# Attention and ternary feed-forward block: QKV weights in six loads in order of use, x added by VectorE, centred w2

**Profile.** The page is one execution under the profiler, slowest core; times in us unless marked ns, Lnnn a source line. Parts: engine busy times, 40 slices in busy tenths (PEclk is TensorE's granted clock), DMA queues, the critical chain, the costliest instruction groups (busy, mean ns, idle before and its releaser), DMA issues.

```text
span 49.5 us, 1216 instructions; the slowest of 8 cores (48.7 to 49.5 us)
## 1 busy us (share of the span) xinstructions
PE 43.7 (88%) x384; PEld 38.1 (77%) x384; DVE 35.5 (72%) x148; ACT 30.7 (62%) x101; POOL 26.5 (53%) x42
## 2 busy tenths in 40 slices
PE   0899999596999999999999999999999999999500
PEld 0899894284858998687999898989888896999300
DVE  0053967379999999999497997988984744856620
ACT  3600550727994979799999999999089107171000
POOL 4705330140499956297807987660999994040400
PEclk9999999999999999999999999999999999999998
DMA  0494799999300000000000000000000000000101
GB/s 0 112 205 98 163 293 316 285 336 337 136 2 0 0 0 13 7 0 7 0 0 0 0 13 0 0 0 0 0 0 0 13 0 0 0 0 0 53 1 52
DMA packets 1573, 3.02 MB, mean 61 GB/s; under 512 B 160, under 2 KB 1056, under 8 KB 1568
## 3 DMA queue, kind: packets, MB, share of 16 engines
q1 hardware_dynamic: 1568, 2.96, 20.6%
HBM read 2.83 MB, written 0.13 MB: 60 GB/s over the span
## 4 chain that ended last, share of the span: by engine, by line
PE 69%; DMA 14%; DVE 4%; SPq 3%; issue 3%; ACT 3%; DVEq 0%
DMA w_sb<-w_qkv 14%; PE bank L770 12%; PE bank L785 12%; PE bank L759 10%; PE bank L806 8%; PE bank L836 4%; PE bank L846 4%; PE bank L830 4%; PE bank L745 3%; PE bank L736 2%; PE bank L737 2%; PE bank L738 2%; PE bank L746 2%; PE bank L747 2%; SPq L226 2%
## 5 line engine op out<-in xcount | busy, mean ns | idle before, releaser
L273 POOL TENSOR_TENSOR probs<-probs,inv_total 128x512 f32<-128x512 f32 (+1 forms) x16 | 13.6, 865 | 9.2 <-DVE inv_total L520 9.1
L368 ACT ACTIVATE probs<-probs,neg_max 128x256 f32<-128x256 f32 (+1 forms) x32 | 14.3, 453 | 1.5 <-DVE neg_max L513 1.5
L513 DVE CUSTOM_DVE_ANT_0 probs<-bank,mask 128x256 f32<-128x256 f32 (+1 forms) x32 | 9.8, 348 | 0.7 <-PE bank L759 0.6
L770 PE MATMUL bank<-ident,probs 128*128 128x128 f32 x48 | 7.5, 279 | 0.0
L759 PE MATMUL bank<-qk 64*128 64x256 f32 (+1 forms) x64 | 6.6, 340 | 0.2 <-DVE qk L504 0.2
L770 PEld LDWEIGHTS bank<-ident,probs 128*128 128x128 f32 x48 | 5.4, 141 | 1.3 <-issue 0.5
L368 ACT ACTIVATION_READ_ACCUMULATOR probs<-probs,neg_max 128x1 f32 x32 | 6.3, 196 | 0.0
L785 PE MATMUL bank<-probsT,v_sb 128*64 128x128 f32 x96 | 6.1, 277 | 0.0
L852 PE MATMUL bank<-ident 128*128 128x128 f32 x24 | 4.7, 370 | 1.4 <-POOL ident L240 1.4
L340 ACT ACTIVATE w_hi<-w_sb 128x128 fp32r<-128x128 f32 (+2 forms) x8 | 2.9, 407 | 4.9 <-DMA w_sb<-w_qkv 4.9
L759 PEld LDWEIGHTS bank<-qk 64*128 64x128 f32 x64 | 4.6, 186 | 1.6 <-DVE qk L504 0.6
(11 more groups left out here) (92 smaller groups left out, 81.3 us busy)
## 6 DMA issues: line engine op xcount, KB each, us to landing
w_sb<-w_qkv SPq DMA_DIRECT2D x1, 768.0 KB, 8.4
wo_sb<-w_out SPq DMA_DIRECT2D x1, 512.0 KB, 9.4
wf_sb<-w_ffn SPq DMA_DIRECT2D x1, 512.0 KB, 10.2
w_sb<-w_qkv SPq DMA_DIRECT2D x2, 192.0 KB, 4.0
w_sb<-w_qkv SPq DMA_DIRECT2D x1, 384.0 KB, 6.7
x_sb<-x SPq DMA_DIRECT2D x1, 128.0 KB, 2.1
out<-y SPq DMA_DIRECT2D x2, 64.0 KB, 1.7
col_sb<-columns SPq DMA_DIRECT2D x1, 71.0 KB, 9.4
```

The source lines that it names most:

```text
L273: nc.gpsimd.tensor_tensor(p_, p_, inv_total[:, s].unsqueeze(2).to_broadcast([P, 2, keys(s)]), ALU.mult).then_inc(probs_ready, 1)
L368: nc.scalar.activation(p_, p_, ACT.Exp, bias=neg_max[:, s, h:h + 1], scale=-1.0, accum_out=total[:, s, h:h + 1]).then_inc(exp_done, 1)
L513: nc.vector.tensor_tensor_reduce(out=probs[:, s, h, 0:k], in0=ps_score[s][h], in1=mask[:, 2 * P - k:], scale=1.0, scalar=MASKED, op0=ALU.a ...
L770: last = nc.tensor.transpose(ps_T[c][:, o:o + P], probs[:, s, h, kt * P:(kt + 1) * P], ident[:])
```

**Starting point.**

| | value |
|---|---|
| median of 3 runs (lowest, highest) | 51.78 us (51.57, 56.66) |
| the profiled execution's own time | 51.56 us |
| its span, slowest core (all eight) | 49.5 us (48.7 to 49.5) |
| TensorE matmul busy | 43.7 us, 88% of the span |
| VectorE busy | 35.5 us, 72% |
| ScalarE busy | 30.7 us, 62% |
| GpSimd busy | 26.5 us, 53% |
| chain that ended last, by engine | PE 69%, DMA 14%, DVE 4%, ACT 3% |

**Reference program.**

```python
x = x + attention(layernorm(x), w_qkv, w_out)     # 16 heads of 64, causal, 256 keys
x = x + ffn(layernorm(x))

def ffn(x):                                       # hidden width 512
    h = layer_norm(x, ln1_g, ln1_b)
    h = einsum('bsd,hd->bsh', h, ternary_quant(w1)) + b1
    h = gelu(h, approximate=False)
    h = layer_norm(h, ln2_g, ln2_b)
    return einsum('bsh,dh->bsd', h, ternary_quant(w2)) + b2

def ternary_quant(w):
    scale = 1.0 / clip(mean(abs(w)), 1e-05)
    return clip(round(w * scale), -1.0, 1.0) / scale
```

**Patch.** It does five things. (1) The columns of w_qkv lie in DRAM in the order of their use and come in six loads: q and k of pair 0, of pair 1, of pairs 2 and 3, v of pairs 0 to 3, q and k of pairs 4 to 7, v of pairs 4 to 7. Before, four loads brought q, k and v of the pairs together. (2) For tile one, x is no longer added by a matmul with the identity ahead of the output projection; VectorE adds it in the PSUM bank afterwards. (3) The mean of the hidden layer is taken out by centring the rows of w2 (one VectorE instruction over 128x512), in place of a correction after the down projection of each tile. (4) Steps 12 to 15 have their values weighed into a bank of their own, bank 2, and the second tile's output projections run after all of them. (5) The calls of TensorE, VectorE, ScalarE and GpSimd stand in another order. Parts of the diff:

```diff
-        ps_out = [bank[4][:, s % 4 * P:][:, 0:P] for s in range(STEPS)]
+        ps_out = [bank[2 if s >= 12 else 4][:, s % 4 * P:][:, 0:P] for s in range(STEPS)]
...
+            place = 0
             for n, (a, z) in enumerate(W_PIECES):
-                sp.dma_start(w_sb[:, a:z], w_qkv[:, a:z]).then_inc(w_loaded[n], 16)
+                size = 2 * (z - a) * PD
+                sp.dma_start(w_sb[:, a:z].rearrange("p n c d -> p (n c d)"),
+                             w_rows[:, place:place + size]).then_inc(w_loaded[n], 16)
+                place += size
+                if n >= 2:
+                    size = HALF * PD
+                    sp.dma_start(wv_sb[:, (n - 2) * HALF:(n - 1) * HALF].rearrange("p n d -> p (n d)"),
+                                 w_rows[:, place:place + size]).then_inc(wv_loaded[n - 2], 16)
+                    place += size
             sp.dma_start(wo_sb[:], w_out).then_inc(wo_loaded, 16)
             sp.dma_start(wf_sb[:], w_ffn).then_inc(ffn_loaded, 16)
...
             k_low(2)
+            k_low(3)
             normalise(0)
-            k_low(3)
+            v_low(1)
             normalise(1)
-            v_low(1)
...
             w_high(1, 1)
-            q_first()
             w_high(2, 0)
             w_high(2, 1)
+            q_first()
             v_high(0)
+            w_high(3, 0)
             exponential(0, 0)
+            w_high(3, 1)
             exponential(0, 1)
-            w_high(3, 0)
-            w_high(3, 1)
             v_high(1)
             exponential(1, 0)
+            weight_sum(0)
             exponential(1, 1)
+            weight_sum(1)
+            exponential(2, 0)
+            exponential(2, 1)
             probsT_copy(0)
-            weight_sum(0)
-            exponential(2, 0)
...
                 nc.vector.tensor_copy(outT[:, s:s + n].rearrange("p s t -> p (s t)"),
-                                      bank[4][:, s % 4 * P:(s % 4 + n) * P]).then_inc(outT_ready, n)
...
-                nc.vector.tensor_copy(gain_row[:], ps_w2[:, 0:E])
                 nc.vector.tensor_tensor(bias_row[:], ps_w2[:, E:2 * E], b2_row, ALU.add).then_inc(rows_ready, 1)
 
+            def w2_centre():
+
+                dve.wait_ge(w2_gained, 2)
+                dve.wait_ge(w2_summed, 1)
+                nc.vector.scalar_tensor_tensor(out=w2_centred[:], in0=ps_w2[:, 0:E].unsqueeze(1).to_broadcast([P, HC, E]),
+                                               scalar=-1.0 / HID, in1=w2_scaled[:, 0], op0=ALU.mult,
+                                               op1=ALU.add).then_inc(w2_centred_ready, 1)
...
             def ln2(f):
 
                 dve.wait_ge(x1_made, PAIRS * (f + 1))
+                if f == 0:
+                    nc.vector.tensor_tensor(ps_x1[0], ps_x1[0], x_sb[:, 1], ALU.add).then_inc(x_added, 1)
+                    dve.wait_ge(x_added, 1)
                 nc.vector.bn_stats(stats2[:, f], ps_x1[f]).then_inc(ln2_step, 1)
...
-                nc.vector.tensor_scalar(neg_mean[:, f:f + 1], ps_gram[f][:, P + 1:P + 2], 1.0 / HID, None,
-                                        ALU.mult).then_inc(mean_ready, 1)
-
-            def subtract_mean(f):
-
-                dve.wait_ge(mean_ready, f + 1)
-                dve.wait_ge(down_made, HC * (f + 1))
-                nc.vector.scalar_tensor_tensor(out=centred[:, f], in0=gain_row[:], scalar=neg_mean[:, f:f + 1],
-                                               in1=ps_down[f], op0=ALU.mult, op1=ALU.add).then_inc(centred_ready, 1)
 
             def output(f):
                 dve.wait_ge(r3_ready, f + 1)
                 dve.wait_ge(x_bias_ready, f + 1)
-                dve.wait_ge(centred_ready, f + 1)
-                nc.vector.scalar_tensor_tensor(out=y[:, f], in0=centred[:, f], scalar=r3[:, f:f + 1],
+                dve.wait_ge(down_made, HC * (f + 1))
+                nc.vector.scalar_tensor_tensor(out=y[:, f], in0=ps_down[f], scalar=r3[:, f:f + 1],
                                                in1=x_bias[:, f], op0=ALU.mult, op1=ALU.add).then_inc(y_ready, 1)
...
             xT_low(1)
             q_low(1)
+            q_low(2)
             k_first()
             qk_copy(1)
-            q_low(2)
+            qk_copy(2)
             v_low(0)
             mask_and_max(0)
-            qk_copy(2)
             qk_copy(3)
+            q_low(3)
+            mask_and_max(1)
             invert(0)
-            mask_and_max(1)
-            q_low(3)
             v_copy(0)
-            invert(1)
             v_copy(1)
             mask_and_max(2)
             qk_copy(4)
             qk_copy(5)
+            invert(1)
             mask_and_max(3)
             invert(2)
+            mask_and_max(4)
             qk_copy(6)
+            invert(3)
             qk_copy(7)
-            mask_and_max(4)
-            invert(3)
...
             ternary_plus(1)
-            out_copies(8, 4)
             ln2(0)
             ln2_end(0)
+            ternary_plus(0)
+            out_copies(8, 4)
             norm_h(0)
             out_copies(12, 4)
             affine_h(0)
             ln2(1)
             ln2_end(1)
             norm_h(1)
+            affine_h(1)
             w2_rows()
-            affine_h(1)
+            w2_centre()
+            ln3(0)
             residual(0)
-            ln3(0)
             residual(1)
-            subtract_mean(0)
+            ln3(1)
             output(0)
-            ln3(1)
-            subtract_mean(1)
             output(1)
 
         @block.tensor
...
                 if s < 4:
                     pe.wait_ge(v_ready[2], 1)
+                elif s < 12:
+                    pe.wait_ge(outT_ready, s - s % 4)
                 else:
-                    pe.wait_ge(outT_ready, s - s % 4)
+                    pe.wait_ge(scores_masked, 2 * STEPS)
...
-            def add_x(f):
-
-                t = QT - 1 - f
-                if f == 0:
-                    pe.wait_ge(inv_scale_ready, 1)
-                else:
-                    pe.wait_ge(scores_masked, 2 * (PAIRS + 4))
-                nc.tensor.matmul(ps_x1[f], ident[:], x_sb[:, t], start=True, stop=False)
+            def add_x():
+
+                pe.wait_ge(scores_masked, 2 * (PAIRS + 4))
+                nc.tensor.matmul(ps_x1[1], ident[:], x_sb[:, 0], start=True, stop=False)
 
             def project_out(s):
                 p, f = s % PAIRS, s // PAIRS
                 if s == 0:
                     pe.wait_ge(wo_loaded, 16)
-                if p == 0:
-                    add_x(f)
+                if s == 0:
+                    pe.wait_ge(inv_scale_ready, 1)
+                elif p == 0:
+                    add_x()
                 pe.wait_ge(outT_ready, s + 1)
-                nc.tensor.matmul(ps_x1[f], outT[:, s], wo_sb[:, p], start=False,
+                nc.tensor.matmul(ps_x1[f], outT[:, s], wo_sb[:, p], start=s == 0,
                                  stop=p == PAIRS - 1).then_inc(x1_made, 1)
...
             def gram(f, c):
-                pe.wait_ge(scores_masked, 2 * STEPS)
+                pe.wait_ge(outT_ready, STEPS)
                 pe.wait_ge(gelu_done, HC * f + c + 1)
                 nc.tensor.matmul(ps_gram[f], gT[:, f, c, 0:P], gT[:, f, c], start=c == 0,
                                  stop=c == HC - 1).then_inc(gram_made, 1)
 
             def down(f, c):
-                pe.wait_ge(w2_gained, 2)
+                pe.wait_ge(w2_centred_ready, 1)
                 pe.wait_ge(gelu_done, HC * f + c + 1)
                 if f == 0:
                     pe.wait_ge(rows_ready, 1)
                 else:
                     pe.wait_ge(x_bias_ready, 1)
-                nc.tensor.matmul(ps_down[f], gT[:, f, c, 0:P], w2_scaled[:, 0, c], start=c == 0,
+                nc.tensor.matmul(ps_down[f], gT[:, f, c, 0:P], w2_centred[:, c], start=c == 0,
                                  stop=c == HC - 1).then_inc(down_made, 1)
...
             project_first_qk()
             project_qk(1)
+            project_qk(2)
             scores(0)
             scores(1)
-            project_qk(2)
             project_qk(3)
             project_v(0)
             project_v(1)
             scores(2)
             scores(3)
-            transpose_probs(0)
             project_qk(4)
             project_qk(5)
-            transpose_probs(1)
+            transpose_probs(0)
+            scores(4)
+            scores(5)
             project_qk(6)
             project_qk(7)
-            scores(4)
-            scores(5)
+            transpose_probs(1)
+            transpose_probs(2)
             scores(6)
             scores(7)
-            project_v(2)
-            transpose_probs(2)
-            project_v(3)
-            transpose_probs(3)
...
             project_out(5)
+            project_out(6)
             transpose_probs(12)
-            project_out(6)
+            project_out(7)
+            transpose_probs(13)
+            transpose_probs(14)
+            transpose_probs(15)
             weigh_values(8)
             weigh_values(9)
```

(143 more changed lines are left out.)

**Predicted.** The prediction took TensorE to bound the kernel. It summed 0.7 us (addition of x 0.22, tail 0.48) plus 0.3 us from loads, less 0.2 us of gaps, to 0.8 us: 50.9 us, range 50.1 to 51.9 us.

**After the run.** Run time went down by 1.4%.

The ratio of the time after to the time before is 0.9858, with a 95% interval of 0.9818 to 0.9898: 0.73 us less, on 51.7 us. The medians over all 20 executions each (51.88 us before, 55.58 us after) can't be compared, because 8 of before and 12 of after had cores at a granted clock near 0.85; the ratio leaves those out, and one long execution of after. The medians of the rest are 51.73 and 51.02 us.

What follows compares the result with a forecast made beforehand.

Steps and rivals of the forecast that it cites:

- TensorE bounds the kernel: From the first project_v to the last down projection, TensorE's slices are at nine tenths and hold almost the whole wait chain.
- Addition of x: Tile one, ahead of the output projection: the matmul work that goes, 0.22 us on the chain of waits.
- Tail: After the last down matmul: with w2 centred and last Gram products earlier, the output starts where the correction did, 0.48 us less.
- where the centred w2 and the new order make TensorE wait: New gaps on TensorE, counted as 0.2 us lost.
- Loads and order: Front of the kernel: the earlier loads should gain less than they seem to, counted as 0.3 us of gain.
- 0.8 us for the earlier landing: Front: q and k of pairs 2 and 3 arrive some 0.8 us sooner, after 512 KB of weights and not 768 KB.
- VectorE passes on only a part of the earlier landing: Before pairs 4 and 5: VectorE is the next limit, with the same splits, copies and masks before its bank-freeing value copy.

**Why the time fell, and why the prediction of 50.9 us came out near.**

**The main cause.** The time fell by 0.73 us (ratio 0.9858), and the main cause is the six loads together with a call order that uses them. With the four old loads put back into the kernel after it took 1.0005 times the time of before, so the whole gain was gone; with the six loads in the old order 0.9968; with the new feed-forward end (x added by VectorE, w2 centred, the last calls reordered) in the old order 1.0021. With the new loads, order and bank but the old end it took 0.9938, that is 0.32 us less (0.19 to 0.45 us by its interval). On top of that come 0.23 us for the addition of x that TensorE no longer does, and 0.12 us for a shorter end, both read from stretches between fixed instructions on eight cores; together 0.67 us, inside the 0.53 to 0.94 us that the interval of the result leaves. In the two profiled executions the last output starts 0.56 us earlier (median of the cores).

**That TensorE bounds the kernel: nearly right, and taken too literally.** TensorE's matmuls were busy for 43.5 to 44.5 us before and for 43.3 to 44.5 us after, by core, though the median core became 0.5 us shorter. Small waits between matmuls don't show as idle time: in the kernel after, the transposition of the second tile starts 0.24 us behind the product before it, where products that wait for nothing follow each other every 0.11 us, and its matmul rows show no idle time there. The Trainium skill, "Perfetto Trace Analysis", section Identifying the Most-Contended Engine, says that matmul busy time is no good measure of how near TensorE is to its limit. This case agrees, by the ranges of busy time, which don't tell apart two kernels 0.73 us from each other.

**Addition of x, forecast at 0.22 us: right in size, for a reason that the prediction didn't have.** It took the 0.22 us from the chain of waits, as work on the path. In the old order that work filled a wait for VectorE's copy of the first four steps' outputs: with the addition gone from the old order, the first output projection started at 29.22 us instead of 29.21 (core 1). In the new order the scores of four steps, the value products of four and five transpositions stand between that copy and the first projection, and there putting the matmul back cost 0.23 us.

**Tail, forecast at 0.48 us less: the step that failed.** The prediction took the 0.48 us from the correction to the output as gain for the whole kernel. The distance from the last down product to the last output did shrink by 0.45 us (0.57 to 0.12 us on core 1). But the stretch from the first feed-forward product to the last output shrank by 0.12 us only (7.05 to 6.93). The missing 0.33 us is this: before, two down products of the first tile, 0.44 us, stood ahead of the second tile's up products, and TensorE did them while VectorE scaled the transposed hidden input. The centred w2 isn't ready by then, so they now come behind the up products, and TensorE waits. The timeline of the kernel after, core 1, without TensorE's weight loads:

```profile
41.57 0.41 DVE L621 TENSOR_SCALAR h0T<-bank,gc 128x128 f32<-128x128 f32 x1 [0.50 <-PE bank L835]
...
42.09 1.13 PE L841 MATMUL bank<-h0T,tern 128*128 128x128 f32 x8
42.10 0.68 DVE L593 SCALAR_TENSOR_TENSOR w_centred<-bank,w_scaled 128x512 f32<-128x512 f32 x1
...
43.05 0.39 PE L857 MATMUL bank<-w_centred,gT 128*128 128x128 f32 x2
```

The centring (L593) ends at 42.78 us, and the up products (L841) start at 42.09 us, when the scaled input is ready, so no down product can fill the time ahead of them. They start 2.99 us after the first feed-forward product, against 3.17 us before: only 0.18 us sooner, with 0.44 us less work ahead of them, so 0.26 us is lost ahead of them. The starts of the single products say where. Some 0.18 us goes at the second tile's transposition, which now stands one product earlier and waits for VectorE's normalised tile (it starts 0.24 us behind the product before it, and the next product 0.17 us behind it, in place of 0.11 us each), and 0.10 us at the first up product (0.21 us behind the product before it). The other 0.07 us is right behind that wait: the second up product comes 0.18 us after the first. The prediction had put gaps "where the centred w2 and the new order make TensorE wait" at 0.2 us in all; the end alone takes 0.33 us. That the output could start with the last down product also needed the last Gram products to move: with them behind the first tile's down products the output waited 0.28 us longer, for the power on GpSimd.

**Loads and order, forecast at 0.3 us of gain: right in size, 0.32 us, and partly by luck.** The prediction counted the 0.3 us without a working. Its 0.8 us for the earlier landing doesn't come out of the 6.70 us that it named (768 KB in 6.70 us would make 2.2 us of the missing 256 KB), yet 0.8 us is what the traces show: the load with q and k of pairs 2 and 3 lands at 7.4 us and not 8.2 (medians). The projection of pair 2 moved up by 1.4 us (10.12 to 8.72 us, medians), as it now stands ahead of the first scores too, the first value projection by 0.5 us, and pair 4, which waits for VectorE's copy of the values, by 0.5 us, with one transposition (0.44 us) still to do that had been done before. That VectorE passes on only a part of the earlier landing was right: with the six loads alone pair 4 starts 0.1 us earlier. What the prediction did not have is that VectorE's own work became shorter. From the copy of pair 1 (8.7 us in both kernels, core 1) to the first value copy VectorE takes 0.56 us less. The split of the weights of pairs 2 and 3 into their high and low parts (0.48 us for VectorE's share) is now done ahead of it, but VectorE then waits 0.33 us for the product of pair 2; and the split of the late weights takes 0.68 us where it took 1.08, which is the larger part. The rows of VectorE and GpSimd on the slowest core of the kernel before:

```profile
13.09 1.04 POOL L273 TENSOR_TENSOR probs<-probs,inv_total 128x512 f32<-128x512 f32 x1 [2.59 <-DVE inv_total L520]
...
13.60 1.08 DVE L477 SCALAR_TENSOR_TENSOR w_lo<-w_sb,w_hi 128x512 fp32r<-128x512 f32 x1
...
14.09 1.73 POOL L258 TENSOR_TENSOR w_lo<-w_sb,w_hi 128x512 fp32r<-128x512 f32 x1
```

This came with the order and not with the loads. The split took 0.68 or 0.69 us on all cores of every kernel with the new order, the one with four loads too, and 1.07 or 1.08 us on 23 of the 24 cores of the three kernels with the old order, one of which has the six loads. In the old order GpSimd worked all through the split; in the new one, with its part of the split called ahead of the first normalising, it begins some 0.3 us after VectorE (12.59 us, the third row below). No run changed GpSimd's calls alone, so that they are the reason is likely and not shown. The timeline of the kernel after, core 1, shows VectorE without a gap from the copy ahead of the split to the value copies that free the bank:

```profile
11.69 0.69 DVE L515 COPY qk<-bank 128x512 f32<-128x512 f32 x1
...
12.30 0.68 DVE L488 SCALAR_TENSOR_TENSOR w_lo<-w_sb,w_hi 128x512 fp32r<-128x512 f32 x1
...
12.59 1.53 POOL L269 TENSOR_TENSOR w_lo<-w_sb,w_hi 128x512 fp32r<-128x512 f32 x1 [3.68 <-ACT w_hi L351]
...
12.89 0.42 DVE L524 CUSTOM_DVE_ANT_0 probs<-bank,mask 128x256 f32<-128x256 f32 x1
...
13.24 0.42 DVE L524 CUSTOM_DVE_ANT_0 probs<-bank,mask 128x256 f32<-128x256 f32 x1
...
13.58 0.16 DVE L531 RECIPROCAL inv_total<-total 128x2 f32<-128x2 f32 x1
13.66 1.27 DVE L536 COPY v_sb<-bank 128x512 f32<-128x512 f32 x2
...
14.39 0.39 PE L747 MATMUL bank<-xT_hi,w_hi 128*128 128x256 f32 x1
```

The first of the two copies ends near 14.3 us, and pair 4 (the last line) starts at 14.39 us. The 0.32 us of the front come from the run with the old end, so they also hold whatever the new order and the separate bank do in the middle; the bank was not tried alone.

**The sum.** Forecast 0.7 + 0.3 - 0.2 = 0.8 us; found 0.32 + 0.23 + 0.12 = 0.67 us from the parts and 0.73 us measured. It came near because a tail taken at 0.48 us instead of 0.12 us was partly balanced by the allowance for gaps, which was luck, as was the size of the 0.3 us.

**What to carry to other kernels.**

Work on the path that fills a wait is free to keep and worth nothing to remove; before taking its time as a gain, look at what the next instruction on that engine also needs, and when that comes. A step moved from the end of a chain to its start (here the mean, from the output into the weights) also delays whatever used the unmoved operand; here that was two down products which had filled a wait. When calls are reordered, compare the length of the instructions that did not change too: here one VectorE split became 0.40 us shorter. Loads in order of use and a call order that relies on them should be judged together: here they were worth 0.16 us and -0.03 us apart, the latter with the new end included, and 0.73 us with each other.

**What the runs showed of the hardware that was not expected.**

The load of q and k of pairs 4 to 7 landed at very different times from core to core in one execution: 6.5 us after its issue on core 0 and 9.4 us on core 6 in the kernel after. ScalarE's wait for it was 1.0 us and 2.9 us there, and in the kernel with the later Gram products it was 4.2 us on core 2, where that core's span was 51.1 us against 48.4 to 49.1 us on the other seven, at the same granted clock (0.999 to 1.0). That row, from ScalarE's timeline:

```profile
13.94 0.63 ACT L351 ACTIVATE w_hi<-w_sb 128x512 fp32r<-128x512 f32 x1 [4.18 <-DMA w_sb<-w_rows]
```

The metric is the slowest of eight cores, so an order in which ScalarE and VectorE wait for this load ahead of the first exponential and the value copies is exposed to the one late landing. What makes a load late was not tried. The new order is exposed to a second load in the same way: on core 4 of the kernel after ScalarE waits 1.5 us for the feed-forward weights between two exponentials, and that core took 0.47 us more than the median from pair 4 to the first output projection.

The same instruction of VectorE, the split of 128x512 weights into high and low parts, took 0.68 us in one call order and 1.08 us in the other, with four loads in both; the longer time stands where GpSimd was at work during all of it. On one core of the kernel with the new end alone GpSimd stood still for 0.28 us of the split, and it took 0.83 us. That GpSimd's work is the reason was not tried by itself.

The Trainium skill, "DMA: Bandwidth & Descriptors", section Latency and other measured facts, puts an HBM access at high load at 2 us against 0.2 us on average. The landings of core 0 and core 6 lie 2.9 us apart, more than that difference, and no run here shows whether it has a part in them.
